# A retrieval layer's row gathers: 16 instead of 24 issued ahead for the next group

## The chip, the cores and the metric

One core of one Trainium2 chip runs the whole kernel. The metric is the device time of one execution, in microseconds (us); smaller is better. Several runs of each kernel are taken and their median is compared.

## The reference

The kernel computes a decoder of twelve sub-layers over x of 4 x 1024 tokens with 256 features, each followed by a residual sum and a layer norm. The change touches only the last sub-layer, a feed-forward with a retrieval memory:

```
q = (hidden_states @ w_queries.T).reshape(b, t, 2, h, n)
sim = jnp.einsum('btphn,hkpn->pbthk', q, keys)
sx, ix = jax.lax.top_k(sim[0], k)
sy, iy = jax.lax.top_k(sim[1], k)
all_scores = (sx[..., :, None] + sy[..., None, :]).reshape(b, t, h, k * k)
all_idx = (ix[..., :, None] * nk + iy[..., None, :]).reshape(b, t, h, k * k)
scores, pos = jax.lax.top_k(all_scores, k)
indices = jnp.take_along_axis(all_idx, pos, axis=-1)
de = down_embed[indices]
ue = up_embed[indices]
ew = jnp.einsum('btd,bthkd->bthk', hidden_states, de)
ew = jax.nn.silu(ew) * jax.nn.softmax(scores, axis=-1)
experts_states = jnp.einsum('bthk,bthkd->btd', ew, ue)
mlp = jax.nn.silu(hidden_states @ w_gate.T) * (hidden_states @ w_up.T) @ w_down.T
return mlp + experts_states
```

There are 4 heads and 8 picks of each, so 32 rows of the two tables are fetched for every token, and each is used twice: its first 256 numbers for a dot product with the token, its other 256 for a weighted sum.

## The kernel before, in words

The 4096 tokens are cut into 8 groups of 512, and each group into 4 tiles of 128 tokens (t = 0 to 3). `retrieval_ffn` (line 3614) calls `retrieval_step` (line 3695) nine times: an opening step that only searches for group 0, then eight steps that each work on a current group and, except for the last, also search for the group ahead. Steps 2 to 7 are the body of one loop (line 3650). In this text the opening step is step 0 and the eight that follow are steps 1 to 8.

Each engine walks the same list, `retrieval_order` (line 3667). For tile t and head h it holds:

- `dots` (line 3939): VectorE (DVE) forms 8 dot products, one for each of 8 fetched rows, and waits for each row's arrival (line 3944).
- `weigh` (line 3949) and `mix` (lines 3782 to 3790, 3839 to 3846): ScalarE (ACT) makes 8 diagonal matrices and TensorE (PE) multiplies them with the second halves of the rows into PSUM. The last matmul of a mix raises the semaphore `summed`. I write summed(t, h) for the mix of tile t and head h.
- pieces of the search for the next group (line 3919) between them, on DVE; and the layer norm of the group before (`c_sum` to `c_spread`), the query projection and the gated MLP.

A row is fetched by GpSimd (POOL). `fetch_row` (line 3661) is one indirect DMA that gathers 128 rows of 2 KB, one for each token of the tile, into slot n of the buffer `r_got`, which has 32 slots: one tile's worth. So slot n of tile t + 1 may only be filled when the mix of tile t that reads it is done. POOL's own program (lines 3717 to 3732) is in order:

```
for t in range(per):
    for n in range(FETCHED_BEFORE if t == 0 else 0, PICKS):
        if t and n % TOP == 0:
            pool.wait_ge(summed, RHEADS * (t - 1) + n // TOP + 1)
        fetch_row(nc, b, arrived, "pick_now", t, n)
if ahead:
    pool.wait_ge(shifted, 1)
    for n in range(FETCHED_BEFORE):
        if current and n % TOP == 0:
            pool.wait_ge(summed, RHEADS * (per - 1) + n // TOP + 1)
        fetch_row(nc, b, arrived, "pick_next", 0, n)
```

So a step opens on POOL with a copy of the picks (line 3720), issues the slots of tile 0 that are still missing, then the 32 gathers of each of tiles 1 to 3, and ends with the first `FETCHED_BEFORE` = 24 gathers of the next group's tile 0. Every step ends in a barrier of all engines with a clearing of semaphores by SyncE (`step`, line 50, line 55 in the trace). The arrival semaphores of the rows live outside the steps, so a row may land after the barrier.

Of the kernel before, what the change touches and what calls it, by code (L numbers as in the profile page):

```python
# [3653 lines left out]
            add_norm(chip, [group_slice(GROUPS - 1)], norm_ps, ready=lambda _, c: y_ps[:, c, :])  # L3654


FETCHED_BEFORE = 24
PIECES = 16


# [34 lines left out]
def retrieval_step(chip, b, arrived, y_ps, before, now, following):  # L3695
# [8 lines left out]
    with ExitStack() as ctx:  # L3704
# [4 lines left out]
        with step(nc, "rows_taken picks_taken pair_ready gate_ready hidden_ready staged q_ready q_copied turned rows_ready sims_ready sims_copied sims_used "  # L3709
# [8 lines left out]
            def _(pool):  # L3718
                if current:
                    nc.gpsimd.tensor_copy(b["pick_now"][:, :, :], b["pick_next"][:, :, :]).then_inc(picks_taken, 1)  # L3720
                    pool.wait_ge(picks_taken, 1)
# [9 lines that stand above are left out]
# [431 lines left out]
```

## Time and profile before

| | us |
|---|---|
| median of 3 runs | 10649.19 |
| lowest and highest run | 10630.14, 10654.5 |
| the profiled execution | 10658.04 |
| its span on the core | 10656.2 |
| retrieval layer's steps 1 to 8, the closing layer norm and the store included | 1436.92 |
| POOL busy in the whole span | 2286.5 (21%) |

The profiled execution is 1.84 us longer than its span, and 8.85 us over the median of the runs. Times in the rows are microseconds from the start of the span. A row of the order of time gives the start, the length, the engine, the line, the operation with its output and inputs, and in brackets how long the engine had been idle before it and what released it. PEq and SPq are the instruction queues of PE and of SyncE; a release by them at the start of a step is the barrier of line 55. "issue" is time in which an engine waited for nothing that the profile shows.

### The profile page before, as it was taken

Reading aid. Unit: us, or ns where it says so; the run is one execution under the profiler, and the core shown is the slowest. Engines: PE = TensorE matmul, PEld = TensorE weight load, DVE = VectorE, ACT = ScalarE, POOL = GpSimd, SP = SyncE. Lnnn points to the kernel's source line nnn. Section 1 sums busy time; section 2 is a strip of 40 time slices with the busy share of each in tenths; the row PEclk is TensorE's granted clock in tenths of the full one; section 3 lists DMA queues with packets and bytes.
Section 4 is the critical chain, followed back from the end, with each engine's and each line's share of the span. In section 5 each row is a group of like instructions: output and inputs, shape, how many; then the busy total and the mean of one; then the engine's idle time right before and its main releaser. Section 6 shows DMA issues by size and latency. Waiting matters only on the chain. (4 is left out here: it accounts for less than half of the span.)

```text
span 10656.2 us, 120727 instructions
## 1 busy us (share of the span) xinstructions
PE 8354.1 (78%) x42322; PEld 4572.8 (43%) x42322; DVE 5866.7 (55%) x11337; ACT 4348.3 (41%) x7530; POOL 2286.5 (21%) x2066
## 2 busy tenths in 40 slices
PE   4877584975888889889897888888886999656565
PEld 1222253542333356546643544454343444345454
DVE  6777441015667546426624877775543666555554
ACT  3666230111555545326512665562221444333332
POOL 1110102011011011001100443340000100366666
PEclk8888676986999989989997988899886999788787
DMA  3222232112122100000000000000001322356666
GB/s 65 40 46 34 41 61 91 64 48 42 30 41 40 25 13 2 10 12 2 10 0 13 1 1 1 1 3 8 5 1 24 57 47 43 113 184 188 185 181 187
DMA packets 243502, 521.77 MB, mean 49 GB/s; under 512 B 55051, under 2 KB 94837, under 8 KB 241431
## 3 DMA queue, kind: packets, MB, share of 16 engines
q1 hardware_dynamic: 154887, 232.49, 11.0%
q0 software_dynamic: 88064, 282.15, 8.8%
q8 instruction: 320, 5.24, 0.2%
q14 instruction: 231, 1.89, 0.1%
HBM read 425.31 MB, written 75.53 MB: 47 GB/s over the span
## 5 line engine op out<-in xcount | busy, mean ns | idle before, releaser
L818 ACT ACTIVATE probs<-scores 128x1024 f32<-128x1024 f32 (+4 forms) x960 | 868.4, 937 | 877.4 <-PE scores L695 618.3
L907 DVE TENSOR_REDUCE row_max<-ring 128x1 f32<-128x512 f32 (+3 forms) x1792 | 1025.6, 627 | 244.3 <-PE ring L669 219.1
L695 PE MATMUL scores<-query_stack,key_stack 99*128 99x512 bf16 (+3 forms) x2816 | 847.3, 392 | 164.9 <-DVE levels L929 77.5
L3663 POOL DMA_INDIRECT r_got<-in_L_ffn_tables,r_pick_now x832 | 814.9, 979 | 329.4 <-issue 245.0
L3788 PE MATMUL r_psum_y<-r_diagonal,r_got 128*128 128x128 f32 x4096 | 582.6, 312 | 370.0 <-ACT r_diagonal L3845 370.0
L715 PE MATMUL outputs<-probs,head_values 128*32 128x512 f32 (+3 forms) x5632 | 778.9, 628 | 102.3 <-ACT probs L815 99.8
L3788 PEld LDWEIGHTS r_psum_y<-r_diagonal,r_got 128*128 128x128 f32 x4096 | 566.7, 226 | 430.9 <-ACT r_diagonal L3845 425.1
L815 ACT ACTIVATE probs<-levels,quant 128x1024 f32<-128x1024 uint8 x512 | 612.8, 1234 | 328.5 <-DVE levels L929 325.1
L929 DVE TENSOR_SCALAR levels<-scores 128x1024 uint8<-128x1024 f32 x512 | 607.6, 1220 | 177.5 <-PE scores L695 145.5
L669 PE MATMUL ring<-key_stack,query_stack 96*128 96x512 bf16 (+3 forms) x1792 | 607.9, 382 | 62.5 <-DMA key_stack<-normed_parts 39.8
L3597 DVE TENSOR_TENSOR_SCAN ssm_pre<-ssm_pre,added 128x1024 f32<-128x1024 f32 x256 | 570.9, 2271 | 32.3 <-ACT ssm_pre L3555 32.3
L695 PEld LDWEIGHTS scores<-query_stack,key_stack 99*128 99x128 bf16 x2816 | 256.9, 103 | 684.7 <-DVE levels L929 277.0
L3532 PE MATMUL state_sums<-term,constants 128*128 128x512 f32 x1024 | 497.8, 610 | 42.4 <-POOL term L3563 33.7
L2994 POOL TENSOR_TENSOR norm_squares<-qk,rope 128x256 f32<-128x256 f32 x256 | 180.8, 740 | 1571.5 <-DVE qk L2918 1571.5
L3947 DVE CUSTOM_DVE_ANT_0 r_scratch<-r_got,r_rows_now 128x256 f32<-128x256 f32 x1024 | 374.4, 423 | 75.9 <-DMA r_got<-in_L_ffn_tables,r_pick_now 64.2
L2725 PE MATMUL window_products<-wide_w,shifted 128*128 128x512 f32 x768 | 368.0, 632 | 58.4 <-DVE shifted L2895 49.8
L3551 ACT ACTIVATE added_rows<-ssm_du_rows,ssm_state_in_rows 128x128 f32<-128x128 f32 x1280 | 398.2, 386 | 3.4 <-PEq L63 3.4
L669 PEld LDWEIGHTS ring<-key_stack,query_stack 96*128 96x128 bf16 x1792 | 171.2, 103 | 499.3 <-DVE row_max L907 300.1
L3049 PE MATMUL gated_psum<-norm_sum,gated_w 128*128 128x512 f32 x768 | 346.1, 614 | 6.7 <-DVE norm_sum L3096 6.7
L3555 ACT ACTIVATE ssm_pre<-ssm_dt,a_log 128x1024 f32<-128x1024 f32 x256 | 292.4, 1142 | 127.0 <-DVE ssm_pre L3597 127.0
L3845 ACT ACTIVATE r_diagonal<-constants,r_act 128x128 f32<-128x128 f32 x1024 | 313.0, 388 | 57.6 <-DVE r_act L3952 57.2
L3523 PEld LDWEIGHTS added<-constants,added_rows 128*128 128x128 f32 x2048 | 246.7, 145 | 163.2 <-issue 135.7
(653 smaller groups left out, 15562.1 us busy)
## 6 DMA issues: line engine op xcount, KB each, us to landing
joined_heads<-heads_out SPq DMA_DIRECT2D x512, 32.0 KB, 2.0
expert_w<-in_L_ffn_w SPq DMA_DIRECT2D x16, 1024.0 KB, 11.0
r_got<-in_L_ffn_tables,r_pick_now POOLq DMA_INDIRECT x832, 3.7
quant_parts<-parts SPq DMA_DIRECT2D x48, 256.0 KB, 5.4
query_stack<-quant_parts SPq DMA_DIRECT2D x48, 256.0 KB, 8.8
key_stack<-quant_parts SPq DMA_DIRECT2D x48, 256.0 KB, 8.5
query_stack<-cross_parts SPq DMA_DIRECT2D x48, 256.0 KB, 8.3
normed_parts<-parts SPq DMA_DIRECT2D x48, 256.0 KB, 5.6
```

The lines of the kernel that those rows point to most:

```text
L669: last = nc.tensor.matmul(out[:, 0:cols], lhs, k_stack[0:max_row, h, j * GROUP:j * GROUP + cols], start=True, stop=not edge)
L695: last = nc.tensor.matmul(out[:, off:GROUP], keys, q_stack[0:rows, h, half * GROUP + off:(half + 1) * GROUP], start=True, stop=not edge)
L715: last = nc.tensor.matmul(o_ps[SLOT * i:SLOT * (i + 1), half % out_banks, off:GROUP], vals, probs[0:k_rows, n % 2, i // 2, i % 2, off:GROU ...
L815: nc.scalar.activation(dst, levels[:, e % 2, :, :], ACT.Exp, bias=quant[:, 4:5], scale=scale).then_inc(probs_ready, 1)
L818: nc.scalar.activation(dst, s_ps[0:k_rows, 2 * (e % 2):2 * (e % 2) + 2, off:GROUP], ACT.Exp, scale=scale).then_inc(probs_ready, 1)
L907: nc.vector.reduce_max(row_max[:, i, qt, at:at + 1], src[:, 0:cols], AX.X).then_inc(ring_read, 1)
L929: ts(levels[:, e % 2, :, :], s_ps[:, 2 * (e % 2):2 * (e % 2) + 2, :], 0.0, QMAX, ALU.max, ALU.min).then_inc(scores_read, 1)
L3532: last = nc.tensor.matmul(sum_ps[:, half(j)], chip.c(C_ID), term[:, i % 2, half(j)], start=(n == 0), stop=(n == STATES - 1))
L3551: last = nc.scalar.activation(scaled[:, i % 2, t, :], du_rows[:, t, c, :], ACT.Copy, scale=b_rows[:, t, n:n + 1])
L3597: nc.vector.tensor_tensor_scan(state[:, i % 2, :], decay[:, i % 2, :], added[:, i % 2, :], 0.0, ALU.mult, ALU.add).then_inc(state_ready, 1)
L3663: nc.gpsimd.indirect_dma_start(out=b["got"][:, n, :], out_offset=None, in_=b["tables"], in_offset=bass.IndirectOffsetOnAxis(ap=b[picks][:, ...
L3788: last = nc.tensor.matmul(y_ps[:, c, t * P:(t + 1) * P], row, b["diagonal"][:, k % 2, n, :], start=False, stop=(k == RHEADS * per - 1 and ...
```

## The change

One constant is changed. It appears in two loops of POOL's program: where a step's own tile 0 begins, and where the gathers for the next group end.

```diff
-FETCHED_BEFORE = 24
+FETCHED_BEFORE = 16
 PIECES = 16
```

In a step, the gathers of slots 16 to 23 of tile 0 are therefore issued at the start of the step that uses them, before those of slots 24 to 31, and not at the end of the step before. They read the same picks, from `r_pick_now` in place of `r_pick_next`.

## Rows read from the trace of the kernel before

**Rows 1.** Windows, steps 1, 2, 8: length, busy (count) of PE, PEld, DVE, ACT, POOL; PE clock, DMA share, GB/s

```profile
9219.28:9390.52 171.24, 103.60 (x592) 81.66 (x592) 99.06 (x483) 55.59 (x160) 125.43 (x129) 0.83 0.65 197
9390.52:9569.71 179.19, 109.64 (x620) 86.72 (x620) 102.63 (x490) 59.70 (x165) 124.81 (x129) 0.82 0.61 188
...
10481.59:10656.20 174.61, 108.31 (x608) 90.29 (x608) 63.19 (x292) 55.01 (x160) 104.08 (x105) 0.78 0.59 181
```

**Rows 2.** Order of time on POOL from the end of step 1 into step 2

```profile
9384.05 0.95 POOL L3663 DMA_INDIRECT r_got<-in_L_ffn_tables,r_pick_next  x1 [0.30 <-issue]
9390.52 0.29 POOL L3720 COPY r_pick_now<-r_pick_next 128x128 uint32<-128x128 uint32 x1 [5.53 <-SPq L55]
9391.21 0.97 POOL L3663 DMA_INDIRECT r_got<-in_L_ffn_tables,r_pick_now  x1 [0.40 <-POOL r_pick_now L3720]
...
9406.43 0.95 POOL L3663 DMA_INDIRECT r_got<-in_L_ffn_tables,r_pick_now  x1 [5.01 <-PE r_psum_y L3788]
...
9431.47 0.94 POOL L3663 DMA_INDIRECT r_got<-in_L_ffn_tables,r_pick_now  x1 [4.95 <-PE r_psum_y L3788]
```

**Rows 3.** Order of time at the same border: DVE's last instruction, ACT's first

```profile
9370.59 0.69 DVE L3918 TENSOR_TENSOR r_hidden<-r_gate,r_psum_pair 128x512 f32<-128x512 f32 x1 [3.14 <-ACT r_gate L3824]
...
9390.58 1.06 ACT L3811 ACTIVATE r_rows_now<-r_rows_next 128x1024 f32<-128x1024 f32 x1 [20.07 <-PEq L63]
```

**Rows 4.** Order of time, step 0 into step 1: POOL, and DVE's last instruction of step 0

```profile
9217.82 0.19 DVE L3908 TENSOR_TENSOR r_weight_next<-r_score 128x32 f32<-128x32 f32 x1
...
9219.28 0.29 POOL L3720 COPY r_pick_now<-r_pick_next 128x128 uint32<-128x128 uint32 x1 [10.21 <-SPq L55]
...
9231.27 0.94 POOL L3663 DMA_INDIRECT r_got<-in_L_ffn_tables,r_pick_now  x1 [1.13 <-PE r_psum_y L3788]
...
9241.74 0.94 POOL L3663 DMA_INDIRECT r_got<-in_L_ffn_tables,r_pick_now  x1 [0.67 <-PE r_psum_y L3788]
```

**Rows 5.** Waits, 9178 to 10620 us: waiting instruction, releaser, total us, times, longest

```profile
POOL r_got L3663 <- PE r_psum_y L3788: 81.2, 20, 8.9
```

**Rows 6.** Order of time on POOL: the gathers of steps 3 and 5 that waited for PE

```profile
9587.77 0.94 POOL L3663 DMA_INDIRECT r_got<-in_L_ffn_tables,r_pick_now  x1 [7.35 <-PE r_psum_y L3788]
9612.64 0.95 POOL L3663 DMA_INDIRECT r_got<-in_L_ffn_tables,r_pick_now  x1 [5.06 <-PE r_psum_y L3788]
...
9951.76 0.94 POOL L3663 DMA_INDIRECT r_got<-in_L_ffn_tables,r_pick_now  x1 [8.56 <-PE r_psum_y L3788]
9962.10 0.94 POOL L3663 DMA_INDIRECT r_got<-in_L_ffn_tables,r_pick_now  x1 [0.65 <-PE r_psum_y L3788]
9977.80 0.94 POOL L3663 DMA_INDIRECT r_got<-in_L_ffn_tables,r_pick_now  x1 [5.81 <-PE r_psum_y L3788]
```

**Rows 7.** Order of time on DVE in step 2: first dots of heads 2 and 3, then of tile 1

```profile
9420.35 0.43 DVE L3947 CUSTOM_DVE_ANT_0 r_scratch<-r_got,r_rows_now 128x256 f32<-128x256 f32 x1
...
9426.66 0.42 DVE L3947 CUSTOM_DVE_ANT_0 r_scratch<-r_got,r_rows_now 128x256 f32<-128x256 f32 x1
...
9435.78 0.43 DVE L3947 CUSTOM_DVE_ANT_0 r_scratch<-r_got,r_rows_now 128x256 f32<-128x256 f32 x1 [0.24 <-DVE r_weight_next L3908]
```

**Rows 8.** Gathers by line: duration in ns min/median/max; whole layer, then 9371.5 to 9385.1 us; landings

```profile
L3663 POOL DMA_INDIRECT r_got<-in_L_ffn_tables,r_pick_now x832: 940/946/1199, 9220.0 to 10617.2; - x167
DMA to landing us min/median/max: 3.2/3.7/5.3
...
L3663 POOL DMA_INDIRECT r_got<-in_L_ffn_tables,r_pick_next x11: 942/946/947, 9371.5 to 9384.0; - x11
```

**Rows 9.** Order of time in step 8: POOL's first wait and last gather, DVE's last dot

```profile
10493.33 0.97 POOL L3663 DMA_INDIRECT r_got<-in_L_ffn_tables,r_pick_now  x1 [1.02 <-PE r_psum_y L3788]
...
10617.22 0.95 POOL L3663 DMA_INDIRECT r_got<-in_L_ffn_tables,r_pick_now  x1 [0.30 <-issue]
...
10620.86 0.43 DVE L3947 CUSTOM_DVE_ANT_0 r_scratch<-r_got,r_rows_now 128x256 f32<-128x256 f32 x1 [0.92 <-DMA r_got<-in_L_ffn_tables,r_pick_now]
```

**Rows 10.** A window in the empty end of step 1, columns as in rows 1

```profile
9374.52:9378.52 4.00, 0.00 (x0) 0.00 (x0) 0.00 (x0) 0.00 (x0) 3.09 (x4) 0.50 0.66 198
```

## The prediction

> **What bounds the kernel now.** The change touches only the retrieval layer, so everything is read from there. The page's chain of waits follows the end of the program no further than the closing layer norm, so the bound has to be found step by step. I read the windows by step first, then the border between two steps in order of time, engine by engine, and last the waits of POOL.
>
> The windows [rows 1] show no engine that is busy all through: in step 2 PE works 109.64 of 179.19 us, DVE 102.63, POOL 124.81. But a gather is followed by a gap of 0.30 us that is put down to issue [rows 2], so POOL takes about 0.95 + 0.30 = 1.25 us for each gather, and the 128 gathers of a step take 160 us. POOL is the fullest engine. The border shows that it also sets the end: in step 1 DVE finishes its last instruction at 9371.28, and ACT then has nothing for 20.07 us [rows 3]. POOL goes on alone with gathers for the next group until 9385.00, and 5.53 us later the next step opens [rows 2]. Meanwhile no other engine works, and the clock granted to PE stands at 0.50, the lower of its two levels, 1.2 GHz [rows 10]. So a step is as long as POOL's gathers, POOL's waits inside the step, and about 6 us of border.
>
> POOL's waits are the second thing to see. It waited 20 times for PE's mixes, 81.2 us in all [rows 5]. Nearly all of it lies at the opening of the steps. In step 2 POOL issues its 8 missing gathers, waits 5.01 us for summed(0, 0), issues 16 gathers and waits 4.95 us for summed(0, 2) [rows 2]; from there on it does not wait. Steps 3 and 5 show the same pattern with 7.35 + 5.06 = 12.41 us and with 8.56 + 0.65 + 5.81 = 15.02 us [rows 6]; steps 4 and 7 are like step 3, step 6 is like step 5. Step 1 has 1.13 + 0.67 = 1.80 us [rows 4], step 8 only 1.02 us [rows 9].
>
> So the kernel has POOL waiting at the start of a step, with nothing to do until the first mixes free slots, and everybody waiting for POOL at the end of it.
>
> **The change, part by part.** No instruction is added or removed. In each of seven borders (step 0 into 1, ..., step 7 into 8) eight gathers, with their DMAs, move from the end of the earlier step past the barrier, the semaphore clearing by SyncE and POOL's copy of the picks, to the start of the later step. Eight of them take 8 x 1.25 = 10.0 us of POOL. At the end they also lose one wait, for summed(3, 2), which costs nothing today: the last gathers go out with a gap of 0.30 us [rows 2]. SyncE issues no DMA in these steps, so no transfer but other gathers is passed.
>
> *The end of a step.* In steps 1 to 7 POOL's last gather goes out 10.0 us earlier: in step 1 at about 9374.1, done at 9375.0. DVE's last instruction ends at 9371.28, so POOL is still last. I take the release to follow POOL's end by the same 5.53 us. In step 0 it does not: there POOL had been idle for 10.21 us when step 1 opened, and DVE, which finished at 9218.01, was what the barrier waited for, 1.27 us before the opening [rows 4]. So step 0 gains nothing. The same 1.27 us bounds the others from below: with a release by DVE at step 1's end, step 2 could open at 9372.55, and I only ask for 9380.5. Another 8 us of cover is left.
>
> *The start of a step.* Sixteen gathers go out instead of eight, and the gathers of tile 1 queue behind them on POOL. In step 2 they last until 9391.21 + 20.2 = 9411.4. By then summed(0, 0), seen at 9406.43, is in, and tile 1's first sixteen gathers follow at once until 9431.5. That is when summed(0, 2) comes [rows 2]. So in step 2 the 10.0 us of new work fit into 9.96 us of waits, and POOL begins on head 2 of tile 1 when it does today.
>
> Does a later row hold up DVE, and through it the mixes that POOL waits for? Slots 16 to 23 will leave first, from 9391.21 to about 9401.2, and a row lands 3.7 us after issue, 5.3 at the longest [rows 8]. They are there by 9406.5; DVE asks for the first at 9420.35. Slots 24 to 31 leave until 9411.4 and are there by 9416.7; DVE asks at 9426.66 [rows 7]. Tile 1's first eight are issued 5 us later than now, by 9421.4, and DVE asks at 9435.78. The cover is 9 to 14 us in the loop, most of it the layer norm and the search that DVE does between the heads. If it were gone, DVE would wait, and the searches queued behind it too; that is a rival below.
>
> *Step by step.* The work of step k grows by 10.0 at its start and shrinks by 10.0 at its end; what its own waits swallow is gained.
>
> - Step 0: nothing, DVE ends it.
> - Step 1: 1.80 us of waits are filled, so -1.8.
> - Step 2: -10.0 (9.96). Steps 3 to 7 have 12 to 15 us of waits, more than enough: -10.0 each. Together -60.
> - Step 8: it has the longer start and no gathers to lose at its end: +10.0 - 1.02 = +9.0. It is bound by POOL to the last row: the last gather goes out at 10617.22 and DVE's last dot waits for a row [rows 9].
>
> The sum is -1.8 - 60 + 9.0 = **-53 us**. The profiled execution had 10658.04 us, which gives 10605; it stood 9 us above the median of the runs, 10649.19, which gives **10596**. I forecast against the median.
>
> *Unknown costs.* A gather beside a busy DVE may take longer than alone. Alone it is 946 ns in the middle and 947 at most; over the layer the middle is again 946, but the longest is 1199 [rows 8]. The two ends for the moved gathers are thus 0 and 0.25 us each, 2.0 us a step. I take 0, where the medians agree. Steps 3 to 7 could hide 2.0 us in the 2 to 5 us of waits that are left to them, so the bad end is three steps (1, 2, 8), +6 us. The Trainium skill, in "GPSIMD Engine Reference", section "Key points", says that GpSimd shares its SBUF interfaces with VectorE and is held up by VectorE instructions with two SBUF inputs, which the dots are; it speaks against moving gathers from an empty stretch to a busy one. The equal medians do not bear that out for the ordinary gather, the 1199 ns may; by the rule the sum would be about -47, by the rows -53.
>
> The other unknown is PE's opening: its clock is at the lower level when the step opens, after 19 us without work. The gap shrinks to some 9 us. The window 3 to 7 us after DVE's end already shows the lower level [rows 10], so I count no gain. If the first mixes did come earlier, the waits that steps 3 to 7 have left, 2.4, 2.4, 5, 5 and 2.4, about 17 us, could go too: at most -70.
>
> **The rivals.**
>
> - *Contention on POOL* (above): the gathers at the start are slow beside DVE, 10602. For it is the 1199 ns, against it the median. 6%.
> - *Another engine becomes the bound.* If DVE and PE ended their step 10 us later than now, because tile 1's rows come 5 us later and DVE then runs late all through, the 8 us of cover would leave 8 us instead of 10 for each of seven borders, or about -39: 10610. Against it: DVE's end follows POOL's last gathers of tile 3, and these do not move in steps 2 to 7. 5%.
> - *Late rows, slower than before.* If rows of slots 16 to 23 came later than DVE asks for them, DVE would stand at head 2 with the search queued behind it, summed(0, 2) would come up to 10.0 us later, and POOL would wait as before after its longer start. Then no step gains, and the 10.0 us of step 8 are left over: 10659. It decides when a row takes longer than the 19 us from its issue to DVE's dot in step 2; the longest landing is 5.3. 5%.
>
> **How the numbers follow.** My forecast, 10596, has 84%. A measurement of this kernel can tell about 0.2%, 21 us, from no change, so "faster" means under 10628. Around the forecast I set +6 for contention and +14 for the second rival upward, -17 for the vanished waits downward, and 12 us for the spread of the runs (10630 to 10654): the range is 10567 to 10622. It leaves out the third rival and the far tails. Faster: the forecast, the first rival and most of the second, less something for what I may not have seen, 0.89. Same: the third and the rest, 0.08. Slower needs late rows and slow gathers together, 0.03.
>
> **What would show it.** In the changed profile there should be 896 gathers from `r_pick_now` and 128 from `r_pick_next`; POOL's wait for PE should fall from 81.2 to about 18 us; ACT's idle time at the borders from 20 to about 10; steps 2 to 7 should be some 10 us shorter, step 8 9 us longer, step 1 nearly as long as now. I am wrong if DVE waits for rows at heads 2 or 3 of tile 0, if the borders stay 20 us, or if POOL's gathers at the opening come at a pitch well over 1.25 us.

## The result and the profile after

The changed kernel takes 10574.98 us in the median of 11 runs (10569.17 to 10620.93), the kernel before 10641.23 us in the median of 11 (10630.14 to 10675.31). The ratio, changed over before, is 0.9952 with a 95% interval of 0.9937 to 0.9966: about 51 us saved, between 36 and 67. The profiled execution of the changed kernel has 10613.14 us, its span is 10611.3, 44.9 us less than before. The changed kernel's median lies lower than the ratio alone would give, because its runs fall into a lower group, 10569 to 10575, and an upper one from 10594 to 10621; the profile belongs to the upper one. That is taken up in the first experiment.

The windows by step show where the time came from; columns as in [rows 1], with steps 1, 2, 7 and 8 and the sum over all eight; the last line is the same sum before.

```profile
9221.79:9392.21 170.42, 110.68 (x592) 87.45 (x592) 100.00 (x483) 55.70 (x160) 125.62 (x129) 0.82 0.64 198
9392.21:9561.93 169.72, 107.13 (x620) 83.89 (x620) 102.78 (x490) 59.73 (x165) 124.58 (x129) 0.85 0.65 199
...
10251.94:10426.29 174.35, 113.45 (x620) 90.10 (x620) 102.48 (x490) 59.71 (x166) 125.53 (x129) 0.81 0.66 193
10426.29:10611.30 185.01, 109.85 (x608) 91.47 (x608) 63.70 (x292) 55.03 (x160) 112.07 (x113) 0.78 0.60 182
sum 1389.51, PE 883.92 PEld 703.37 DVE 779.49 ACT 468.90 POOL 987.81; mean PE 110.49 PEld 87.92 DVE 97.44 ACT 58.61 POOL 123.48
...
sum 1436.92, PE 878.16 PEld 701.18 DVE 777.74 ACT 468.84 POOL 977.58; mean PE 109.77 PEld 87.65 DVE 97.22 ACT 58.61 POOL 122.20
```

The eight steps take 1389.5 us after 1436.9, which is 47.4 us less; the layers ahead of them took 2.5 us longer in this execution, so the span shows 44.9. Step 2 is 9.5 us shorter than in [rows 1], step 1 only 0.8, and step 8 is 10.4 us longer. POOL's busy time in a step has not changed (124.58 us in step 2 after 124.81).

The same border as in [rows 2, 3], in order of time: POOL into step 2, then DVE's last and ACT's first instruction, then DVE's first dots of heads 2 and 3 of tile 0.

```profile
9385.57 0.94 POOL L3663 DMA_INDIRECT r_got<-in_L_ffn_tables,r_pick_next  x1 [0.30 <-issue]
9392.21 0.29 POOL L3720 COPY r_pick_now<-r_pick_next 128x128 uint32<-128x128 uint32 x1 [5.70 <-SPq L55]
9392.92 0.97 POOL L3663 DMA_INDIRECT r_got<-in_L_ffn_tables,r_pick_now  x1 [0.42 <-POOL r_pick_now L3720]
...
9413.33 0.95 POOL L3663 DMA_INDIRECT r_got<-in_L_ffn_tables,r_pick_now  x1 [0.31 <-issue]
...
9433.56 0.95 POOL L3663 DMA_INDIRECT r_got<-in_L_ffn_tables,r_pick_now  x1 [0.30 <-issue]
...
9382.64 0.69 DVE L3918 TENSOR_TENSOR r_hidden<-r_gate,r_psum_pair 128x512 f32<-128x512 f32 x1 [3.67 <-ACT r_gate L3824]
...
9392.26 1.06 ACT L3811 ACTIVATE r_rows_now<-r_rows_next 128x1024 f32<-128x1024 f32 x1 [9.71 <-PEq L63]
...
9422.30 0.42 DVE L3947 CUSTOM_DVE_ANT_0 r_scratch<-r_got,r_rows_now 128x256 f32<-128x256 f32 x1
...
9428.63 0.43 DVE L3947 CUSTOM_DVE_ANT_0 r_scratch<-r_got,r_rows_now 128x256 f32<-128x256 f32 x1
```

Three things are to be seen. POOL still closes step 1: DVE ends at 9383.33, POOL at 9386.51, and the release comes 5.70 us behind POOL, as the 5.53 us of [rows 2]; ACT's empty time is 9.71 us after 20.07. At the opening, POOL runs without a pause: the gather at 9413.33 is the 17th of the step, tile 1's first, and the one at 9433.56 is the 33rd, head 2 of tile 1, 41.4 us after the opening, as it was 41.0 us after it before. Where [rows 2] had waits of 5.01 and 4.95 us, the idle time is that of the ordinary issue. And DVE comes to heads 2 and 3 30.1 and 36.4 us after the opening, 29.8 and 36.1 before [rows 7]; no dot there waits for a row, and no dot of tile 0 does in any of the eight steps.

The waits over the layer say the same in sums (columns as in [rows 5]).

```profile
ACT r_rows_now L3811 <- PEq L63: 92.3, 8, 20.7
DVE r_scratch L3947 <- DMA r_got<-in_L_ffn_tables,r_pick_now: 78.0, 97, 2.7
POOL r_got L3663 <- PE r_psum_y L3788: 17.0, 11, 4.8
```

POOL's wait for PE has fallen from 81.2 us [rows 5] to 17.0. DVE's wait for rows has grown from 64.2 us to 78.0, 11.2 us of it in steps 1 and 8, where POOL had hardly any waits to fill. The gathers by line confirm the move of 64, eight at each of the eight borders from step 0 to step 8 (the prediction counts seven borders, but its numbers of gathers are these):

```profile
L3663 POOL DMA_INDIRECT r_got<-in_L_ffn_tables,r_pick_now x896: 940/946/1195, 9222.5 to 10571.6; - x180
L3663 POOL DMA_INDIRECT r_got<-in_L_ffn_tables,r_pick_next x128: 942/946/1163, 9181.3 to 10419.6; - x128
```

### The profile page after: what moved, and what is told of

It is laid out like the page before. It is cut to its first block and busy times, and to the rows that moved or that the text cites. A ratio compares the mean times of both kernels' runs of the same rounds, so it can differ in the third digit from the quotient of the medians.

```text
span 10611.3 us, 120727 instructions
## 1 busy us (share of the span) xinstructions
PE 8369.6 (79%) x42322; PEld 4580.3 (43%) x42322; DVE 5869.2 (55%) x11337; ACT 4348.1 (41%) x7530; POOL 2289.2 (22%) x2066
## 5 line engine op out<-in xcount | busy, mean ns | idle before, releaser
L3663 POOL DMA_INDIRECT r_got<-in_L_ffn_tables,r_pick_now x896 | 877.3, 979 | 287.5 <-issue 267.5
```

Of the source, the lines that this page charges most:

```text
L3663: nc.gpsimd.indirect_dma_start(out=b["got"][:, n, :], out_offset=None, in_=b["tables"], in_offset=bass.IndirectOffsetOnAxis(ap=b[picks][:, ...
```

## The experiments

Times of the layer are the sums of steps 1 to 8, as above; they leave the earlier layers out.

**The changed kernel again**, no edit.

> The changed kernel once more, unaltered, to see where two levels of its runs (about 10570 and 10603 to 10621 us) part. Theory: POOL's filled waits give 53 us, so the profile stands near 10595, and a run at the low level differs inside the retrieval steps 2 to 7, where POOL's remaining waits for PE (17.0 us in the first profile) fall to under 5 us. Rival: the levels come from an earlier layer; then the retrieval steps 1 to 8 again take 1389 us within 5 us, and the first gather of the layer starts up to 40 us earlier than 9181.

Five runs had a median of 10591.22 us, the ratio to before was 0.9945 (0.9932 to 0.9958). The profile fell into the lower group, 10571.1 us of span: 40.2 less than the first profile. The layer's first gather, its windows and POOL's wait:

```profile
9151.76 1.01 POOL L3663 DMA_INDIRECT r_got<-in_L_ffn_tables,r_pick_next  x1 [217.59 <-DVE r_weight_next L3908]
```

```profile
sum 1378.58, PE 876.33 PEld 696.78 DVE 779.34 ACT 469.10 POOL 985.46; mean PE 109.54 PEld 87.10 DVE 97.42 ACT 58.64 POOL 123.18
```

```profile
POOL r_got L3663 <- PE r_psum_y L3788: 10.5, 11, 2.8
```

The first gather goes out 29.5 us earlier than at 9181.29 in the first profile, in layers that the change does not touch. The layer itself is 10.9 us shorter, more than the rival allowed. So both are true: about three quarters of the gap between the two executions lies in earlier layers, one quarter in the retrieval layer, above all in steps 6, 7 and 8 (3.0, 2.8 and 2.2 us shorter), while POOL's wait for PE was 10.5 us after 17.0, not under 5. Steps 6 and 7 differ in PE's clock too. Here is the stretch from 15 to 45 us after the opening of step 6, in the first profile and in this one (columns as in [rows 1]):

```profile
10092.63:10122.63 30.00, 20.45 (x130) 19.22 (x131) 15.12 (x77) 14.18 (x37) 19.81 (x21) 0.77 0.65 193
...
10060.33:10090.33 30.00, 19.89 (x147) 18.28 (x148) 16.23 (x81) 15.35 (x41) 22.02 (x23) 0.89 0.64 202
```

POOL's gather for head 2 of tile 1 waited 4.80 us where the mean granted clock was 0.77, and 1.31 us where it was 0.89. Over steps 2 to 7 of all profiles here, whenever this gather waited for PE it went out 45.3 to 45.7 us after the opening if the stretch shows 0.77, and 40.0 to 44.1 us if it shows 0.83 or 0.89. The two go together; what sets the clock there was not tried.

**The kernel before again**, no edit.

> The kernel before once more, for the spread of its profile. If the wandering of 20 to 40 us between runs comes from the earlier layers, the first gather of the layer lies anywhere between 9150 and 9200 us, and the retrieval steps 1 to 8 take 1437 us within 12 us, POOL waiting 70 to 85 us for PE. If the first profile of before was an outlier in the retrieval layer, the steps differ by more than 12 us.

One run: 10652.29 us, the first gather at 9172.83, POOL waiting 79.5 us for PE, and the layer as long as in the first profile within 0.3 us, though single steps differ by up to 3.0 us:

```profile
sum 1437.17, PE 878.60 PEld 699.76 DVE 776.91 ACT 468.88 POOL 978.65; mean PE 109.83 PEld 87.47 DVE 97.11 ACT 58.61 POOL 122.33
```

So the layer saves 47 to 48 us in one profile of the changed kernel and 58 to 59 in the other. A difference of 3 us in a single step is not more than two profiles of one kernel show.

**The end alone.** Steps 1 to 7 leave eight gathers out, and nobody issues them later.

```diff
-                    for n in range(FETCHED_BEFORE):
+                    for n in range(16 if current else FETCHED_BEFORE):
...
-                            dve.wait_ge(arrived[n], 16 * per * now + 16 * (t + 1))
+                            groups = 16 * (per - 1 if 16 <= n < 24 else per) * now
+                            dve.wait_ge(arrived[n], groups + 16 * (t + 1))
```

> The half of the change at the end of a step, alone: steps 1 to 7 no longer issue the gathers of slots 16 to 23 ahead, and nothing issues them later. Left out: from the second group on, heads 2 of tile 0 work on the rows that lie in these slots from the tile before. Theory: POOL's last gathers set the end of a step, so each of steps 1 to 7 is 10 us shorter than before and step 8 unchanged: steps 1 to 8 take about 1367 us after 1436.9, ratio near 0.9934, and POOL still waits 81 us for PE. Rival (another engine closes the step as soon as POOL is earlier): less than 5 us a step, above 1402 us.

The ratio was 0.9935 (0.9915 to 0.9955). Windows of steps 1, 2 and 8, the sum, and POOL's wait:

```profile
9197.17:9359.59 162.42, 107.27 (x592) 84.48 (x592) 98.82 (x483) 55.71 (x160) 118.41 (x121) 0.85 0.65 194
9359.59:9530.00 170.41, 110.90 (x620) 87.67 (x620) 102.58 (x490) 59.71 (x165) 117.56 (x121) 0.83 0.61 186
...
10391.49:10564.30 172.81, 106.92 (x608) 89.37 (x608) 62.91 (x292) 55.02 (x160) 104.21 (x105) 0.78 0.60 183
sum 1367.13, PE 876.13 PEld 696.51 DVE 776.70 ACT 468.89 POOL 928.11; mean PE 109.52 PEld 87.06 DVE 97.09 ACT 58.61 POOL 116.01
```

```profile
POOL r_got L3663 <- PE r_psum_y L3788: 80.4, 20, 8.8
```

The layer takes 1367.1 us, 69.8 less than before, against 70 expected. Of this 1.8 us are in step 8, which the edit does not touch; steps 1 to 7 give 68.0, from 8.8 to 11.8 us each. POOL's waits at the openings are all still there (80.4 us), and yet these steps are about 10 us shorter: the last gathers of a step lie on the path for nearly their whole length.

**The start alone.** All 24 gathers stay at the end, and slots 16 to 23 are fetched a second time at the opening.

```diff
-                        for n in range(FETCHED_BEFORE if t == 0 else 0, PICKS):
+                        for n in ([*range(16, 24), *range(FETCHED_BEFORE, PICKS)] if t == 0 else range(PICKS)):
...
-                            dve.wait_ge(arrived[n], 16 * per * now + 16 * (t + 1))
+                            if not 16 <= n < 24:
+                                dve.wait_ge(arrived[n], 16 * per * now + 16 * (t + 1))
+                            else:
+                                dve.wait_ge(arrived[n], 16 * (per + 1) * now + 16 * (t + 2))
```

> The half of the change at the start of a step, alone: 24 slots are still issued ahead, and slots 16 to 23 are fetched a second time at the start of the step, before slots 24 to 31; DVE waits for the second arrival. Theory: POOL's waits for the first mixes swallow it: steps 2 to 7 as before within 2 us each, step 1 longer by 8 us, step 8 by 9 to 10 us; steps 1 to 8 take about 1455 us, ratio near 1.0017, POOL's wait for PE falls from 81 to about 18 us. Rival (late rows hold up DVE and the mixes, or gathers beside DVE are slow): 10 us or more in each of the eight steps, above 1510 us.

The ratio was 1.0021 (1.0012 to 1.0030).

```profile
9210.08:9391.12 181.04, 109.83 (x592) 86.56 (x592) 100.30 (x483) 55.69 (x160) 133.62 (x137) 0.82 0.66 198
9391.12:9572.35 181.23, 109.74 (x620) 86.69 (x620) 102.44 (x490) 59.72 (x165) 133.24 (x137) 0.82 0.66 198
...
10486.87:10671.60 184.73, 111.20 (x608) 93.89 (x608) 63.87 (x292) 55.02 (x160) 111.75 (x113) 0.77 0.60 182
sum 1461.52, PE 877.61 PEld 698.25 DVE 779.21 ACT 469.00 POOL 1045.68; mean PE 109.70 PEld 87.28 DVE 97.40 ACT 58.62 POOL 130.71
```

```profile
POOL r_got L3663 <- PE r_psum_y L3788: 11.1, 9, 2.8
```

Eight more gathers in each of eight steps, 80 us of POOL at 1.25 us each, cost 24.6 us in the layer, where 18 were expected: 9.8 in step 1, 10.1 in step 8, and 4.7 over the six steps between. In step 1 eight more gathers are 8.2 us of busy time (133.62 after 125.43) and 2.4 of gaps, with 1.2 us to fill. Those six are where the waits were, and the waits are gone (11.1 us). Steps 2 and 3 missed the 2 us by 0.04 and 0.5, less than two profiles of one kernel differ. No dot of tile 0 waits for a row in any step. The late rows and slow gathers of the rival, above 1510 us, are far off. The two halves add up to 24.6 - 69.8 = -45.2 us, and the whole change measured -47.4 and -58.3 in its two profiles.

**All 32 slots ahead**, `FETCHED_BEFORE = 32`.

> All 32 slots of tile 0 are issued ahead, the mirror image of the change. Theory (gathers at a step's end lie on the path, gathers at its start fill POOL's waits): 10 us more at the end of each of steps 1 to 7 and nothing back at their starts, where POOL only waits longer for the first mix, and 5 us in step 0: +75 us against the kernel before (24), a ratio near 1.007; POOL's wait for PE rises from 81 to about 160 us. Rival (late rows: early arrival of rows helps DVE): no slower than before. Rival (the end of a step is set by another engine): within 10 us of before.

The ratio was 1.0078 (1.0066 to 1.0091), the layer 70.8 us longer than before and step 0 another 4.9.

```profile
9427.15:9616.67 189.52, 109.48 (x620) 86.76 (x620) 102.28 (x490) 59.72 (x165) 124.77 (x130) 0.81 0.58 178
...
sum 1507.72, PE 872.75 PEld 694.27 DVE 775.97 ACT 468.86 POOL 970.80; mean PE 109.09 PEld 86.78 DVE 97.00 ACT 58.61 POOL 121.35
```

```profile
POOL r_got L3663 <- PE r_psum_y L3788: 159.4, 16, 19.7
```

POOL now waits 159.4 us for PE at the openings, because it has nothing else left to issue there, and pays for the moved gathers at the ends: steps 1 to 7 are 70.4 us longer, step 8 only 0.4.

**Eight slots ahead**, `FETCHED_BEFORE = 8`.

> Only 8 slots are issued ahead. Theory: 20 us more at each start against waits of 10 to 15 us, and at each end the release comes 19 us after the last gather of tile 3, set by DVE's last instruction and no longer by POOL, so 18 us earlier than before in place of 20: -46 us against the kernel before, ratio near 0.9957, some 7 us above the changed kernel; POOL's wait for PE about 0; step 8 longer by 19 us than before (near 194 us); ACT's idle time at the borders about 2 us. Rival (late rows): DVE waits for rows of heads 1 to 3 of tile 0 in steps 2 to 7, and the time is above the kernel before.

The ratio was 0.9975 (0.9963 to 0.9987), the layer 27.3 us shorter than before: the sign is right, the 46 us are not. The windows of steps 2 and 8 and the sum, then step 1's end in order of time.

```profile
9410.41:9584.69 174.28, 116.27 (x620) 92.77 (x620) 103.65 (x490) 59.72 (x165) 125.42 (x130) 0.81 0.62 193
...
10454.99:10647.20 192.21, 117.69 (x608) 99.67 (x608) 64.07 (x292) 55.01 (x160) 119.41 (x121) 0.74 0.60 186
sum 1409.62, PE 914.15 PEld 736.93 DVE 787.09 ACT 469.06 POOL 998.67; mean PE 114.27 PEld 92.12 DVE 98.39 ACT 58.63 POOL 124.83
```

```profile
9401.74 0.95 POOL L3663 DMA_INDIRECT r_got<-in_L_ffn_tables,r_pick_next  x1 [0.31 <-issue]
...
9408.74 0.69 DVE L3918 TENSOR_TENSOR r_hidden<-r_gate,r_psum_pair 128x512 f32<-128x512 f32 x1 [3.59 <-ACT r_gate L3824]
...
9410.41 0.29 POOL L3720 COPY r_pick_now<-r_pick_next 128x128 uint32<-128x128 uint32 x1 [7.72 <-SPq L55]
```

```profile
L3663 POOL DMA_INDIRECT r_got<-in_L_ffn_tables,r_pick_now x120 | 117.1, 976 | 36.7 <-issue 36.3 <-POOL r_pick_now L3720 0.4
```

Here the second rival of the prediction is real: POOL ends at 9402.69, DVE at 9409.43, and the release follows DVE by 0.98 us (by 1.2 to 1.4 us at the six borders behind this one). Steps 2 to 7 take 173.8 to 174.3 us, some 3 us more than I expected. Most of that is the border: in step 2 the release came 21.1 us after the last gather of tile 3 (9584.69 after 9563.55), not 19, and 20.4 to 20.8 us in steps 3 to 7. Why DVE needs that much longer behind the last rows is not shown. The rest is small: the two waits that I had counted for step 2 hold the ordinary gap of 0.30 us each, and POOL was busy 125.42 us after 124.81 [rows 1]. Slower gathers are not the reason: in step 2 a gather took 976 ns in the mean (the last fence), and in the same step of the kernel before 978:

```profile
L3663 POOL DMA_INDIRECT r_got<-in_L_ffn_tables,r_pick_now x104 | 101.7, 978 | 41.1 <-issue 30.8 <-PE r_psum_y L3788 10.0 <-POOL r_pick_now L3720 0.4
```

The dots of tile 0 were not the reason either: between the opening and 9480 us DVE waited 2.0 us for rows.

**24 ahead in step 0, then 12.** One constant becomes two, and the steps choose by their place.

```diff
-FETCHED_BEFORE = 24
+FETCHED_FIRST, FETCHED_BEFORE = 24, 12
...
+                    held = FETCHED_BEFORE if closes else FETCHED_FIRST
...
-                        for n in range(FETCHED_BEFORE if t == 0 else 0, PICKS):
+                        for n in range(held if t == 0 else 0, PICKS):
...
-                    for n in range(FETCHED_BEFORE):
+                    for n in range(FETCHED_BEFORE if current else FETCHED_FIRST):
```

> Step 0 still issues 24 gathers ahead, where DVE is last anyway, and steps 1 to 7 issue 12. Theory: step 1 gains 15 us, step 2 10, steps 3 to 7 12 to 15 each, step 8 loses 14: -78 us against the kernel before, ratio near 0.9927, about 25 us under the changed kernel. Rival (the gathers of step 0 lie on the path too): step 0 some 10 us longer than in the changed kernel, and the gain against it only about 15 us.

The ratio was 0.9939 (0.9924 to 0.9954). Steps 1, 2 and 8 and the sum:

```profile
9198.77:9356.28 157.51, 107.27 (x592) 84.48 (x592) 98.92 (x483) 55.70 (x160) 114.46 (x117) 0.86 0.62 194
9356.28:9526.95 170.67, 111.88 (x620) 89.14 (x620) 103.04 (x490) 59.71 (x165) 125.50 (x129) 0.83 0.64 198
...
10381.16:10569.60 188.44, 112.04 (x608) 93.67 (x608) 63.98 (x292) 55.02 (x160) 115.92 (x117) 0.77 0.60 184
sum 1370.83, PE 890.23 PEld 712.18 DVE 780.51 ACT 468.55 POOL 985.09; mean PE 111.28 PEld 89.02 DVE 97.56 ACT 58.57 POOL 123.14
```

The layer is 66 us shorter than before, not 78. Step 1 fell to 157.5 as expected, and step 0 kept its length, so the gathers of step 0 are free. But steps 2 to 7 stay between 170.6 and 171.1 us, 1024.9 us together, where the second profile of the changed kernel has 1026.2: once POOL has no wait left, 128 gathers and the border are the length of a step, and moving more of them gains nothing. I had counted 77 us for these six steps and they gave 66: each wait that I had counted holds the ordinary gap of 0.30 us, and POOL was busy 6.6 us longer over the six (in step 2 125.50 us after 124.81 [rows 1]).

**24 ahead in step 0, then 16**, the same edit with 16 for 12.

> The changed kernel, but step 0 still issues 24 gathers ahead, as it did before. Theory: step 0 has room for them, so step 1 is about 12 us shorter than in the changed kernel (near 157 us) and all else as there: steps 1 to 8 near 1370 us, ratio near 0.9935. Rival (the room in step 0 is not there): step 0 gets longer by what step 1 gains, and the time equals the changed kernel's, 0.995.

The ratio was 0.9933 (0.9917 to 0.9950).

```profile
9205.03:9368.01 162.98, 107.42 (x592) 84.61 (x592) 98.80 (x483) 55.70 (x160) 118.37 (x121) 0.85 0.65 194
...
sum 1379.57, PE 880.43 PEld 700.73 DVE 778.03 ACT 469.00 POOL 980.86; mean PE 110.05 PEld 87.59 DVE 97.25 ACT 58.63 POOL 122.61
```

Step 1 is 7 us shorter than in the changed kernel. The 157 us I expected were read off the run before, whose step 1 also issues four gathers less; eight gathers less at the start could give 8, the 10.0 us of the gathers without the 1.8 us of waits that come back. The sum lies between those of the changed kernel's two profiles, and the ratios of all three overlap: the gain of these two versions over the changed kernel is seen in step 1 alone, not in the whole time.

## Why the prediction came out as it did

The forecast was 10596 us in a range of 10567 to 10622; the median is 10574.98, and the ratio gives -51 us where the sum was -53. The mechanism held: gathers left the ends of the steps, where POOL worked alone, and filled its waits at the openings. That -51 and -53 lie so close is in part luck: the interval of the ratio reaches from -36 to -67, and the layer's own windows give -47.4 us in one profile and -58.3 in the other, one on either side. By its steps:

- *POOL sets the end of a step, 10.0 us at each of the ends of steps 1 to 7.* Shown by the end alone: -68.0 us in these steps against 70. The prediction's example for it, step 1, was misread: it left DVE's end where it was and asked for step 2 at 9380.5, 161.2 us after step 1, but the start of step 1 is longer too. DVE ended 161.5 us after that step's opening, not 152.0, and step 2 opened after 170.4. The sum, which gives step 1 only -1.8, is not touched by this.
- *The cover behind it.* The second rival did not come with the change: 3.2 us lie between DVE's end and POOL's in step 1, and the 5.70 us of border still follow POOL. With eight slots ahead it came.
- *The waits swallow the start.* Shown by the start alone. The late-row rival falls with the same run. The waits were counted a little too high: each one in [rows 2, 4, 6, 9] contains the 0.30 us that follow a gather anyway. Without them step 1 has 1.20 us to fill, step 2 9.36 and step 8 0.72, and the sum is -51 instead of -53.
- *Step by step*, the layer measured -47.4 and -58.3 us against -52.8. Step 1 gave -0.8 and -1.7 (forecast -1.8), steps 2 to 7 -57.0 and -64.9 (forecast -60), step 8 +10.4 and +8.2 (forecast +9.0). The largest single miss is step 7 in the first profile, 6.8 us instead of 10: 4.24 us of wait for PE were left there, where 2.4 had been forecast. The low end of the range had counted on such waits moving, and they moved both ways.
- *PE's opening.* No gain was counted for the shorter gap, and the clock shows none: in the last 4 us ahead of every opening the granted clock is 0.50 in the changed kernel as before, and in the first 15 us of step 2 it is 0.79 after 0.80.
- *Step 0 gains nothing.* From the first gather to the opening of step 1 it took 40.5 us before, and 40.5 and 40.8 after.
- *The cost of a gather beside a busy DVE* was put at 0 because the medians agree, 946 ns alone and beside. Where POOL is the bound, the mean counts, and it is 978 ns in step 2 of the kernel before: some 30 ns above the lone gather, or 0.24 us a step for the eight that move. Over the layer this is hardly seen. POOL's busy time in steps 1 to 8 grew by 10.2 and 7.9 us; eight gathers more fall into these steps, because step 0 issues eight less, and they make up 7.6 us of it, which leaves 2.6 and 0.3 for all gathers together. That is far from the 2.0 us a step that the longest gather, 1199 ns, had set as the bad end. So the rule of the Trainium skill ("GPSIMD Engine Reference", "Key points") on the SBUF interfaces that GpSimd shares with VectorE, which I had weighed against the change, has at most a small effect in these runs. Whether it is DVE's two inputs that lengthen those gathers, no run here separates.
- *The spread.* I had set 12 us for it from three runs. The median lies 21 us under the forecast: 8 of them because the kernel before has a median of 10641.23 in eleven runs, not 10649.19, and 13 because the changed kernel's middle run fell into the lower of its two groups; its five later runs have 10591.22 in the median. The runs of the kernel before later covered 10626 to 10684. The sum holds nothing of this, so a median this near to the low end of the range is chance.

## What to carry to other kernels

When a queue works alone at the end of a step and waits for others at its beginning, the work that is prefetched across the border should only be as much as its consumers need before the queue can catch up; every further piece is paid at the end and buys a wait at the start. Price it by both waits, step by step, and look for the steps that have no waits (here the first and the last), as they gain nothing or give back what the others gain. Once the queue has no wait left, prefetching still less does not help: with 8 ahead the layer was 20 to 31 us longer than with 16. Fewer or cheaper instructions on the queue would be the next thing to try. No run here shows it: the end alone leaves 56 gathers out, but works on old rows in their place.

## What was not expected of the hardware

The layers ahead of this one are the same instructions in all kernels here, but their length wanders from execution to execution: the first gather went out at 9181.29 and 9151.76 us in the two profiles of the changed kernel, and at 9197.07 us with eight slots ahead. One stretch, the causal attention layer from DVE's last reciprocal of the sub-layer before it to the first one of its own norm, shows how. First the kernel before, then the changed kernel again; columns as in [rows 1].

```profile
7254.72:9133.28 1878.56, 1606.88 (x8595) 785.20 (x8594) 1005.08 (x1912) 634.61 (x913) 105.40 (x68) 0.86 0.16 27
```

```profile
7243.89:9109.25 1865.36, 1590.21 (x8595) 778.39 (x8594) 1004.40 (x1911) 633.83 (x913) 105.41 (x68) 0.87 0.16 27
```

The numbers of instructions agree to one, DVE's, ACT's and POOL's busy times within 1 us, but PE is busy 16.7 us longer where its mean granted clock is 0.86 and not 0.87, and the stretch is 13.2 us longer. A change of half a percent in one layer is therefore read more surely from the windows of that layer than from the whole time, though the layer itself differed by 10.9 us between the two profiles of the changed kernel. What moves the clock between executions of one program was not tried.
